# A gated cross-attention and expert block on one core: layer normalisation statistics of three groups at once, or group by group

## The chip, the cores and the metric

The kernel runs on one core of a Trainium2 chip. Time is the device time of one execution in microseconds; of several runs the median is given. TensorE is called PE, VectorE DVE, ScalarE ACT, GpSimd POOL and SyncE SP, as in the profile.

## The reference

x holds 64 sequences of 64 tokens with 256 features (4096 tokens in all), the context 64 x 64 rows of 128.

```python
x = x + tanh(g_xattn) * xattn(layernorm(x), ctx)      # 16 heads of 128, 8 key/value heads
x = x + tanh(g_ffn) * experts(layernorm(x))           # 8 experts, the best 2 per token, inner size 352

def layernorm(x, eps=1e-5):
    m, v = mean(x, -1), var(x, -1)
    return (x - m) / sqrt(v + eps)
```

What the change touches is the first of the two layer normalisations, ahead of the attention.

## The kernel before

Tokens are cut into 32 tiles of 128 and these into G = 8 groups of J = 4 tiles (512 tokens). The attention's weights are folded first (M = Wq Wk, N = Wv Wo), and then the attention runs in 32 turns, u = 4g + q: turn u does quarter q (four heads) of group g. Each engine has its own written-out list of instructions, in which turn follows turn; semaphores join the lists. Nothing is scheduled by a tool, so an instruction can't start before the one ahead of it in its engine's list.

PE's list in turn u: `scores(u)` (L1321, 48 products); `x_m(u + 1)` (L1301, 24 products, into four PSUM banks); a first part of `project(u - 2)` (L1339); in quarter 2 the transposes of the next group's normalised x (L1255); `probs_t(u - 1)`, the transposes of the probabilities (L1353); the rest of `project(u - 2)`; `head_outputs(u - 1)` (L1369), in two halves. In quarter 0 of the groups from 2 on, the routing of an earlier group puts `route_positions` (L553 to L558) ahead of `head_outputs`, and the second half waits for a semaphore that `route_places` gives on DVE.

Three waits in this list matter here. `x_m(u + 1)` writes the banks that held the head outputs, so for each bank it waits until `outputs_low(u - 2)` (DVE, L1032) has read them. `probs_t(u - 1)` waits for `normalise_probs(u - 1)` (POOL, L779, one multiplication of 128 x 1024). The second half of `head_outputs` waits for `route_places` as said.

DVE's list in turn u, in this order: `masked_max(u)` (L1013, L1019); the low half of the first pair of heads of `xm` (L1004); routing steps in quarter 0, experts' maxima in quarters 0 and 1; the low half of the second pair (L1004); `normalise(g + 1)` in quarter 1 (L933, the normalised x of the next group); in quarter 0 `route_places` (L565, L567); `row_inverse(u)` (L1026), a reciprocal that waits for ACT's exponentials (L854) and releases POOL's L779; `outputs_low(u - 1)` (L1032, four of them, one a bank, each after ACT's `outputs_high`, L868).

The layer normalisation of group g needs three things. `token_stats` on DVE: per tile one BATCH_NORM_STATS2 (L941) and one BATCH_NORM_AGGREGATE (L944), then for the set as a whole variance + eps, a seed for 1/sqrt by a shift and a subtraction, and -v/2 (L948 to L951). `first_newton` on POOL: three Newton steps of four small operations (L765) and one last multiplication (L768), each waiting for the one before it. Then `normalise` on DVE, which waits for the set that its group is in. The sets are a table:

```python
LN_SETS = ((0,), (1,), (2, 3, 4), (5, 6, 7))
```

Set 0 is taken before the turns and set 1 in turn 1. Sets 2 and 3 are taken in the third and fourth turn (u = 2 and 3): in DVE's list set 2 stands ahead of `row_inverse(2)` and set 3 behind `row_inverse(3)`, both ahead of that turn's `outputs_low`. On POOL `first_newton(u)` stands in turns 1, 2 and 3 behind `normalise_probs(u - 1)`. In turn 2 it also stands behind the all-reduce over partitions of the context's maximum (L790) and a memset (L791).

After the turns comes the expert part: 78 tiles of rows, from a table that DVE works out, with PE's L1606 to L1637.

Of the kernel before, what the change touches and what calls it, by code (L numbers as in the profile page):

```python
# [17 lines left out]
def bass_flamingo_gated_block(  # L18
# [20 lines left out]
    H = wq_t.shape[0] // P  # L39
    KV = wk_t.shape[0] // P  # L40
    E, _, GU = w_gu_t.shape
    F = GU // 2
    KC = D // P
    TILES = B * T // P
    J = 4
    G = TILES // J
# [21 lines left out]
    with es:  # L68
# [59 lines left out]
        assert ctx_at + TILES * C <= E * EW  # L128
        ctx_all = stage[:, ctx_at:ctx_at + TILES * C]

        LN_SETS = ((0,), (1,), (2, 3, 4), (5, 6, 7))

        def ln_set(g):

            return [g in one for one in LN_SETS].index(True)

# [503 lines left out]
        def expert_split(pool, e, i):  # L640

            first, n, which = pieces[i]
            if i == 0:
                pool.wait_ge(s_fch, FCH * (e + 1))
            full = ew32[:, e, first:first + n]
            hi = ew16[:, e, 2 * first:2 * first + n]
            lo = ew16[:, e, 2 * first + n:2 * (first + n)]
            tmp = split_tmp[:, 0:n]
            steps = ((tmp, full, f_scale[:, e, which:which + 1].to_broadcast([P, n]), ALU.mult), (hi, tmp, c_one[:].to_broadcast([P, n]), ALU.mult), (lo, tmp, hi, ALU.subtract))
            for k, (out, a, b, op) in enumerate(steps):  # L650
                pool.tensor_tensor(out, a, b, op).then_inc(s_fsp, 1)
                pool.wait_ge(s_fsp, 9 * e + 3 * i + k + 1)
# [8 lines left out]
        with nc.Block() as block:  # L661
# [61 lines left out]
            def _(pool):  # L723
# [32 lines left out]
                def first_newton(n):  # L756

                    tiles = slice(LN_SETS[n][0] * J, (LN_SETS[n][-1] + 1) * J)
                    cols = slice(0, len(LN_SETS[n]) * J)
                    v, t, y = nwt[:, 0, tiles], nwt[:, 1, tiles], rstd[:, tiles]  # L760
                    pool.wait_ge(s_lnseed, n + 1)
                    k = NW * n
                    for _ in range(3):
                        for o, a, b, op in ((t, y, y, ALU.mult), (t, t, v, ALU.mult), (t, t, c_1p5[:, cols], ALU.add), (y, y, t, ALU.mult)):
                            pool.tensor_tensor(o, a, b, op).then_inc(s_lnn, 1)  # L765
                            k += 1
                            pool.wait_ge(s_lnn, k)
                    pool.tensor_tensor(y, y, c_ln[:, cols], ALU.mult).then_inc(s_lnr, 1)  # L768
# [12 lines left out]
                for u in range(Q * G + 1):  # L781
                    g, q = u // Q, u % Q
                    if u >= 1:
                        normalise_probs(u - 1)
                    if u == 2:
                        pool.wait_ge(s_nprod, NNB)
                        pool.wait_ge(s_wmxp, 1)
                        pool.memset(ew32[:, 0:E // 2, NGU + 2 * D:EW], 0.0).then_inc(s_pad, 1)
                        pool.wait_ge(s_cmxp, 1)
                        pool.partition_all_reduce(cmx_all[:], cmx_own[:], P, bass.bass_isa.ReduceOp.max).then_inc(s_cmxb, 1)  # L790
                        pool.memset(ew32[:, E // 2:E, NGU + 2 * D:EW], 0.0).then_inc(s_pad, 1)  # L791
                    if 1 <= u <= 3:
                        first_newton(u)
                    if q == 1 and g == 1:
                        expert_split(pool, 0, 0)
                    if q == 1 and g >= 2:
                        route_scatter(pool, g - 2)
                    if q == 2 and g >= 1:
                        route_newton(pool, g - 1)
                    if q == 2 and g == 1:  # L800
                        expert_split(pool, 0, 1)
                    if q == 3 and g == 1:
                        expert_split(pool, 0, 2)
                    if q == 3 and g >= 1:
                        expert_split(pool, g, 0)
                    if q == 3 and g >= 2:
                        expert_split(pool, g, 1)
                    if q == 0 and g == 2:
                        expert_split(pool, g - 1, 1)
                    if q == 0 and g >= 2:  # L810
                        expert_split(pool, g - 1, 2)

                route_scatter(pool, G - 2)
                route_newton(pool, G - 1)
# [103 lines left out]
            def _(dve):  # L918
                chain = [0]

                def step(ins):
                    link(dve, s_dve, chain, ins)
# [117 lines left out]

                token_stats(LN_SETS[0])
                normalise(0)
# [66 lines left out]
                for u in range(Q * G):  # L1109
                    g, q = u // Q, u % Q  # L1110
# [5 lines left out]
                    if u == 1:  # L1116
                        token_stats(LN_SETS[1])

# [35 lines left out]
                        xt_low(g + 1)  # L1154
                    if q == 2 and g >= 1:
                        route_rows_first(dve, g - 1)
                    if u == 2:
                        token_stats(LN_SETS[2])
                    if q == 3 and g >= 1:
                        route_low(dve, g - 1)  # L1160
                        route_shift(dve, g - 1)
# [11 lines left out]
                    if q == 2 and g >= 1:  # L1173
                        expert_scale(dve, g)
                    if u == 3:
                        token_stats(LN_SETS[3])
                        step(dve.tensor_scalar(consts[:, 2:3], inv_of[:, 0:1], inv_of[:, 4:5], SCORES_SCALE, ALU.mult, ALU.mult))
                    if u >= 1:
                        outputs_low(u - 1)
# [524 lines left out]
```

## Time and profile before

| | us |
|---|---|
| runs, median of 3 | 906.48 (904.0 to 910.63) |
| the profiled execution | 905.69 |
| its span, first to last instruction | 903.9 |
| PE busy | 795.4 (88%) |
| DVE busy | 633.1 (70%) |
| ACT busy | 461.0 (51%) |
| POOL busy | 394.4 (44%) |

Busy time counts instructions of an engine, not its waits for semaphores. Times in the rows are microseconds from the span's start. "PEclk" is the clock that TensorE was granted as a share of 2.4 GHz; 0.50 is 1.2 GHz. A timeline row gives start and length of a run of like instructions (x says how many), and in brackets how long the engine was idle before it and what ended that. Spans on POOL are rough.

### The profile page before, as it was taken

The page shows a single profiled execution, that of the slowest core. Times are in us where ns is not written, and L with a number is a line of the kernel's source. Part 1 is how long each engine was busy: PE and PEld are TensorE (multiplying, and loading weights), DVE is VectorE, ACT ScalarE, POOL GpSimd, SP SyncE. Part 2 cuts the span into 40 slices and gives each one's busy share as a digit, 9 for nine tenths or more (in the row PEclk, how much of TensorE's full clock was granted, in tenths as well). Part 3 has the DMA queues.
Part 4 walks back from the last instruction along what each step waited for, and adds up shares of the span by engine and source line. Part 5 has one row for each costly group of instructions (what it writes and reads, how often), then busy time and mean ns, then how long its engine had stood idle before and what let it go on. Part 6 is the DMA issues. An engine that isn't in the chain of part 4 may idle for free. (4 is left out here: it accounts for less than half of the span.)

```text
span 903.9 us, 21002 instructions
## 1 busy us (share of the span) xinstructions
PE 795.4 (88%) x7117; PEld 591.5 (65%) x7118; DVE 633.1 (70%) x1315; ACT 461.0 (51%) x1533; POOL 394.4 (44%) x468
## 2 busy tenths in 40 slices
PE   4787899799999999999999988403999999999995
PEld 4355577567676777767677767301777777777774
DVE  5878879788878879788789775363555555555553
ACT  1485476567675867767676754101333333333331
POOL 2011324464654455345546545440444444444444
PEclk9799899899999999999999998755999999999998
DMA  8908311011021020030120110242244443444431
GB/s 273 292 1 268 118 33 30 2 40 65 2 69 36 2 98 7 2 103 2 40 66 1 37 48 1 71 122 65 49 80 70 76 73 66 70 70 73 74 68 20
DMA packets 58779, 60.59 MB, mean 67 GB/s; under 512 B 8912, under 2 KB 52560, under 8 KB 58704
## 3 DMA queue, kind: packets, MB, share of 16 engines
q1 hardware_dynamic: 41824, 41.13, 16.0%
q0 software_dynamic: 14304, 16.87, 10.7%
q10 hardware_dynamic: 2576, 1.60, 0.7%
q8 instruction: 46, 0.75, 0.4%
q14 instruction: 29, 0.24, 0.1%
HBM read 36.28 MB, written 25.13 MB: 68 GB/s over the span
## 5 line engine op out<-in xcount | busy, mean ns | idle before, releaser
L1497 POOL DMA_INDIRECT out<-big x78 | 121.1, 1552 | 167.2 <-DVE big L1559 157.2
L1339 PE MATMUL banks<-mn,big 128*128 128x256 f16 x1536 | 181.5, 276 | 8.2 <-DVE big L1032 8.2
L1301 PE MATMUL banks<-xt_hi,mn 128*128 128x512 f16 x512 | 164.2, 393 | 21.5 <-DVE big L1032 15.9
L854 ACT ACTIVATE big<-big,nmax 128x64 f32<-128x64 f32 x512 | 170.1, 337 | 8.6 <-DVE nmax L1019 8.6
L1339 PEld LDWEIGHTS banks<-mn,big 128*128 128x128 f16 x1536 | 151.8, 99 | 34.0 <-issue 9.0
L1613 PE MATMUL banks<-big 128*128 x936 | 166.9, 315 | 3.5 <-DVE big L1551 3.5
L1527 ACT ACTIVATE big<-banks,t_sc 128x352 f32<-128x352 f32 x78 | 43.2, 554 | 168.3 <-PE banks L1613 168.2
L842 ACT ACTIVATE big<-banks 128x1024 f16<-128x1024 f32 x64 | 64.9, 1014 | 120.7 <-PE banks L1301 120.7
L1555 DVE TENSOR_TENSOR big<-banks,big 128x384 f16<-128x384 f32 x78 | 43.5, 558 | 106.3 <-ACT big L1521 106.3
L1613 PEld LDWEIGHTS banks<-big 128*128 128x128 f16 x936 | 91.0, 98 | 41.0 <-issue 4.8
L779 POOL TENSOR_TENSOR big<-big,rinv 128x1024 f32<-128x1024 f32 x32 | 60.9, 1903 | 129.0 <-DVE rinv L1026 128.5
L1301 PEld LDWEIGHTS banks<-xt_hi,mn 128*128 128x128 f16 x512 | 51.6, 101 | 84.1 <-issue 21.4
L1301 PE MATMUL banks<-xt_lo,mn 128*128 128x512 f16 x256 | 100.7, 393 | 0.0
L854 ACT ACTIVATION_READ_ACCUMULATOR big<-big,nmax 128x1 f32 x512 | 97.6, 191 | 0.0
L1004 DVE SCALAR_TENSOR_TENSOR big<-banks,big 128x512 f16<-128x512 f32 x128 | 82.1, 684 | 18.6 <-ACT big L842 17.2
L1631 PE MATMUL banks<-big 128*128 x702 | 89.5, 273 | 4.4 <-DVE big L1555 2.9
L1032 DVE TENSOR_TENSOR big<-banks,big 128x512 f16<-128x512 f32 x128 | 79.3, 682 | 18.8 <-ACT big L868 18.3
L868 ACT ACTIVATE big<-banks 128x512 f16<-128x512 f32 x128 | 66.0, 601 | 36.5 <-PE banks L1369 35.9
L1631 PEld LDWEIGHTS banks<-big 128*128 128x128 f16 x702 | 66.8, 98 | 23.5 <-issue 11.0
L591 POOL DMA_INDIRECT expert_rows<-big,slot x64 | 64.0, 1000 | 19.3 <-issue 17.1
L1369 PE MATMUL banks<-big,ctx_s 64*128 64x256 f32 x512 | 64.7, 392 | 6.9 <-DVE big L1004 3.7
L1369 PEld LDWEIGHTS banks<-big,ctx_s 64*128 64x128 f32 x512 | 46.9, 188 | 15.9 <-issue 6.9
(197 smaller groups left out, 1249.4 us busy)
## 6 DMA issues: line engine op xcount, KB each, us to landing
big<-expert_rows SPq DMA_DIRECT2D x78, 129.0 KB, 2.1
big<-in_w_gu_t SPq DMA_DIRECT2D x8, 704.0 KB, 7.2
out<-x_res SPq DMA_DIRECT2D x8, 512.0 KB, 3.0
x_res<-in_x SPq DMA_DIRECT2D x7, 512.0 KB, 8.5
big<-in_wq_t SPq DMA_DIRECT2D x4, 512.0 KB, 11.0
ctx_t_s<-in_ctx_t SPq DMA_DIRECT2D x8, 256.0 KB, 2.8
ctx_s<-in_ctx SPq DMA_DIRECT2D x8, 256.0 KB, 3.4
big<-in_wo SPq DMA_DIRECT2D x1, 2048.0 KB, 14.7
```

Of the source, the lines that this page charges most:

```text
L591: pool.indirect_dma_start(rows_dram, bass.IndirectOffsetOnAxis(ap=slot[:, j, c:c + 1], axis=0), row[c][:, j, :], None).then_inc(s_scat, 16)
L842: act.activation(xm[0][:, pair], pair_by_batch(pair), ACT.Copy, scale=XM_SCALE).then_inc(s_xma, 1)
L854: e = act.activation(one, one, ACT.Exp, bias=nmax[:, i:i + 1], accum_out=rsum[:, i:i + 1])
L868: act.activation(o_view(o_hi, bank), by_head(bank), ACT.Copy).then_inc(s_oh, 1)
L1004: dve.scalar_tensor_tensor(out=xm[1][:, pair, c], in0=by_batch(2 * pair + c), scalar=XM_SCALE, in1=xm[0][:, pair, c], op0=ALU.mult, op1=AL ...
L1032: dve.tensor_tensor(o_view(o_lo, bank), by_head(bank), o_view(o_hi, bank), ALU.subtract).then_inc(s_ol, 1)
L1301: mm = pe.matmul(xo_ps[:, hh, :], w[:, kc, h, :], r[:, kc, :], start=(n == 0), stop=(n == 3 * KC - 1))
L1339: mm = pe.matmul(acc[:, j, :], o[:, hh, j * P:(j + 1) * P], w[:, h, :], start=(h == 0 and n == 0 and j % 2 == 0), stop=(h == H - 1 and n = ...
L1369: mm = pe.matmul(xo_ps[:, 2 * half + b2, jj * 256:(jj + 1) * 256], ctx_s[g % 2][rows, j, :], pt[rows, j, :, :], start=True, stop=True)
L1497: pool.indirect_dma_start(out_rows, bass.IndirectOffsetOnAxis(ap=xg[i][:, D + 1:D + 2].bitcast(I32), axis=0), ys[i], None, bounds_check=B ...
L1613: mm = pe.matmul(ps[:, 0:F], xh[i % 2][:, kc, :], w_gu[:, e, kc, w, half * F:(half + 1) * F].rearrange("p a f -> p (a f)"), start=(n == 0) ...
L1631: mm = pe.matmul(y_ps[:, 0:D], ih[i % 2][:, c, :], w_dn[:, e, w, c, :].rearrange("p a d -> p (a d)"), start=(n == 0), stop=(n == 3 * NF - 1))
```

## The change

The table becomes one set per group. Groups 0 and 1 keep their places (before the turns, and turn 1). Group g + 1, for g = 1 to 6, is now taken in turn u = 4g, quarter 0 of the group before it: on DVE behind the second pair's L1004 and ahead of `route_places` and `row_inverse`, on POOL at the end of the turn's list. The calls in turns 2 and 3 are gone. Operations per tile are the same; the closing steps of a set (four on DVE, thirteen on POOL) are done eight times instead of four, on 4 columns instead of 4 or 12.

```diff
--- before.py
+++ after.py
@@ -128,7 +128,7 @@
         assert ctx_at + TILES * C <= E * EW
         ctx_all = stage[:, ctx_at:ctx_at + TILES * C]
 
-        LN_SETS = ((0,), (1,), (2, 3, 4), (5, 6, 7))
+        LN_SETS = tuple((g,) for g in range(G))
 
         def ln_set(g):
 
@@ -789,8 +789,8 @@
                         pool.wait_ge(s_cmxp, 1)
                         pool.partition_all_reduce(cmx_all[:], cmx_own[:], P, bass.bass_isa.ReduceOp.max).then_inc(s_cmxb, 1)
                         pool.memset(ew32[:, E // 2:E, NGU + 2 * D:EW], 0.0).then_inc(s_pad, 1)
-                    if 1 <= u <= 3:
-                        first_newton(u)
+                    if u == 1:
+                        first_newton(1)
                     if q == 1 and g == 1:
                         expert_split(pool, 0, 0)
                     if q == 1 and g >= 2:
@@ -809,6 +809,8 @@
                         expert_split(pool, g - 1, 1)
                     if q == 0 and g >= 2:
                         expert_split(pool, g - 1, 2)
+                    if q == 0 and 1 <= g < G - 1:
+                        first_newton(g + 1)
 
                 route_scatter(pool, G - 2)
                 route_newton(pool, G - 1)
@@ -1154,8 +1156,8 @@
                         xt_low(g + 1)
                     if q == 2 and g >= 1:
                         route_rows_first(dve, g - 1)
-                    if u == 2:
-                        token_stats(LN_SETS[2])
+                    if q == 0 and 1 <= g < G - 1:
+                        token_stats(LN_SETS[g + 1])
                     if q == 3 and g >= 1:
                         route_low(dve, g - 1)
                         route_shift(dve, g - 1)
@@ -1173,7 +1175,6 @@
                     if q == 2 and g >= 1:
                         expert_scale(dve, g)
                     if u == 3:
-                        token_stats(LN_SETS[3])
                         step(dve.tensor_scalar(consts[:, 2:3], inv_of[:, 0:1], inv_of[:, 4:5], SCORES_SCALE, ALU.mult, ALU.mult))
                     if u >= 1:
                         outputs_low(u - 1)
```

DVE's list from turn 2 to turn 4, before. L1150 and L956 close the work of turn 2, the rows with stats, mean_var, nwt and rstd are the set of groups 2 to 4, and L1032 is `outputs_low(1)`:

```order
L1150 TENSOR_REDUCE cmx_own<-big 128x1
L956 TENSOR_TENSOR xt_lo<-banks,xt_hi 128x1024
L941 BN_STATS stats<-x_res 128x6 x4
L944 BN_AGGR mean_var<-stats 128x2 x4
L941 BN_STATS stats<-x_res 128x6 x4
L944 BN_AGGR mean_var<-stats 128x2 x4
L941 BN_STATS stats<-x_res 128x6 x4
L944 BN_AGGR mean_var<-stats 128x2 x4
L948 TENSOR_SCALAR nwt<-mean_var 128x12
L949 TENSOR_SCALAR rstd<-nwt 128x12
L950 TENSOR_SCALAR nwt<-nwt 128x12
L951 TENSOR_SCALAR rstd<-rstd 128x12
L1026 RECIPROCAL rinv<-rsum 128x16
L1032 TENSOR_TENSOR big<-banks,big 128x4x2x64 x4
```

DVE's list at the same place, after (DVE's own lines are 2 higher there):

```order
L1152 TENSOR_REDUCE cmx_own<-big 128x1
L958 TENSOR_TENSOR xt_lo<-banks,xt_hi 128x1024
L1028 RECIPROCAL rinv<-rsum 128x16
L1034 TENSOR_TENSOR big<-banks,big 128x4x2x64 x4
L1015 SCALAR_TENSOR_TENSOR big<-banks,consts,mask_b 128x1024
L1021 TENSOR_REDUCE nmax<-big 128x16
L1006 SCALAR_TENSOR_TENSOR big<-banks,big 128x8x64 x2
```

The set between L956 and the reciprocal is gone; `outputs_low(1)` follows the reciprocal as before.

DVE's list in turn 8, before: the end of the routing's choice, the second pair of `xm`, then `route_places` and the reciprocal.

```order
L544 TENSOR_TENSOR oh<-key,best 128x4x8
L1004 SCALAR_TENSOR_TENSOR big<-banks,big 128x8x64 x2
L565 TENSOR_TENSOR pos<-banks,count 128x64
L567 TENSOR_TENSOR count<-banks,count 128x16
L1026 RECIPROCAL rinv<-rsum 128x16
L1032 TENSOR_TENSOR big<-banks,big 128x4x2x64 x4
```

The same place, after:

```order
L544 TENSOR_TENSOR oh<-key,best 128x4x8
L1006 SCALAR_TENSOR_TENSOR big<-banks,big 128x8x64 x2
L943 BN_STATS stats<-x_res 128x6 x4
L946 BN_AGGR mean_var<-stats 128x2 x4
L950 TENSOR_SCALAR nwt<-mean_var 128x4
L951 TENSOR_SCALAR rstd<-nwt 128x4
L952 TENSOR_SCALAR nwt<-nwt 128x4
L953 TENSOR_SCALAR rstd<-rstd 128x4
L565 TENSOR_TENSOR pos<-banks,count 128x64
L567 TENSOR_TENSOR count<-banks,count 128x16
L1028 RECIPROCAL rinv<-rsum 128x16
L1034 TENSOR_TENSOR big<-banks,big 128x4x2x64 x4
```

The statistics of one group now stand between the second pair and L565. Turns 12, 16, 20 and 24 read alike.

POOL's list from the end of turn 2, before. The ISA rows without a tile load POOL's code, the one with cmx_all is the all-reduce:

```order
L790 ISA cmx_all<-cmx_own 128x1
L791 MEMSET big 128x4x256
L765 ISA
L765 TENSOR_TENSOR nwt<-rstd 128x12
L765 TENSOR_TENSOR nwt<-nwt 128x12
L765 TENSOR_TENSOR nwt<-nwt,c_1p 128x12
L765 TENSOR_TENSOR rstd<-rstd,nwt 128x12
```

The same place, after:

```order
L790 ISA cmx_all<-cmx_own 128x1
L791 MEMSET big 128x4x256
L779 ISA
L779 TENSOR_TENSOR big<-big,rinv 128x1024 x2
L765 TENSOR_TENSOR nwt<-rstd 128x4
L765 TENSOR_TENSOR nwt<-nwt 128x4
L765 TENSOR_TENSOR nwt<-nwt,c_1p 128x4
L765 TENSOR_TENSOR rstd<-rstd,nwt 128x4
```

`normalise_probs` of turns 2 and 3 (L779, x2) now come straight behind the memset, and the Newton chain of group 2 behind both.

## Rows read from the trace of the kernel before

**Rows 1.** Turns 3, 4, 5, 8, 12: length, busy per engine, clock, DMA

```profile
85.39:105.09 19.70, 16.40 (x146) 11.03 (x145) 17.37 (x54) 10.30 (x40) 4.58 (x14) 0.91 0.67 220
105.09:124.86 19.77, 16.47 (x147) 11.15 (x145) 14.06 (x35) 10.32 (x40) 6.32 (x15) 0.91 0.06 5
124.86:139.59 14.73, 14.73 (x147) 10.70 (x145) 13.93 (x24) 10.31 (x40) 5.57 (x5) 1.00 0.17 45
...
180.18:196.03 15.85, 15.09 (x154) 10.97 (x153) 13.23 (x29) 10.31 (x40) 10.45 (x8) 1.00 0.01 2
...
243.51:258.42 14.91, 14.91 (x154) 11.04 (x153) 10.87 (x29) 10.30 (x40) 6.29 (x5) 1.00 0.00 1
```

**Rows 2.** Waits, PE, 85 to 125 us: total, times, longest

```profile
PE banks L1301 <- DVE big L1032: 6.4, 2, 3.3
```

**Rows 3.** Timeline, DVE: start, length, instruction, idle before it and its releaser

```profile
60.34 1.39 DVE L941 BATCH_NORM_STATS2 stats<-x_res 128x6 f32<-128x256 f32 x4
...
62.67 0.16 DVE L951 TENSOR_SCALAR rstd<-rstd 128x4 int32<-128x4 int32 x1
...
83.28 1.39 DVE L941 BATCH_NORM_STATS2 stats<-x_res 128x6 f32<-128x256 f32 x4
...
89.10 0.25 DVE L1026 RECIPROCAL rinv<-rsum 128x16 f32<-128x16 f32 x1
...
122.80 0.25 DVE L1026 RECIPROCAL rinv<-rsum 128x16 f32<-128x16 f32 x1 [2.55 <-ACT big L854]
```

**Rows 4.** Timeline, PE, turns 2, 3 and 5

```profile
83.46 2.00 PE L1369 MATMUL banks<-big,ctx_s 64*128 64x256 f32 x16 [1.92 <-issue]
...
98.21 0.98 PE L1353 MATMUL banks<-ident,big 128*128 128x128 f32 x7 [0.23 <-POOL big L779]
...
126.27 0.38 PE L1301 MATMUL banks<-xt_hi,mn 128*128 128x512 f16 x1
...
132.76 0.49 PE L1353 MATMUL banks<-ident,big 128*128 128x128 f32 x3
```

**Rows 5.** Stretches around two waits: columns as in rows 1

```profile
90.00:93.00 3.00, 2.97 (x8) 1.12 (x9) 2.96 (x5) 0.00 (x0) 0.29 (x2) 0.55 1.03 341
...
83.40:87.00 3.60, 3.50 (x64) 3.08 (x64) 3.53 (x17) 2.06 (x4) 0.24 (x1) 1.00 1.04 328
```

**Rows 6.** Timeline, ACT, end of turn 2

```profile
84.63 2.06 ACT L868 ACTIVATE big<-banks 128x512 f16<-128x512 f32 x4 [3.28 <-PE banks L1369]
```

**Rows 7.** Timeline, POOL, turns 2 and 3

```profile
82.62 1.02 POOL L791 MEMSET big<- 128x1024 f32 x1
92.64 0.20 POOL L765 TENSOR_TENSOR nwt<-rstd 128x12 f32<-128x12 f32 x1 [8.99 <-issue]
...
96.25 1.90 POOL L779 TENSOR_TENSOR big<-big,rinv 128x1024 f32<-128x1024 f32 x1
```

**Rows 8.** Timeline, DVE and PE, turns 8 and 12

```profile
192.46 1.29 DVE L1004 SCALAR_TENSOR_TENSOR big<-banks,big 128x512 f16<-128x512 f32 x2 [0.15 <-DVE oh L544]
194.21 0.23 DVE L565 TENSOR_TENSOR pos<-banks,count 128x64 f32<-128x64 f32 x1 [0.46 <-PE banks L558]
...
194.10 2.00 PE L1369 MATMUL banks<-big,ctx_s 64*128 64x256 f32 x16
...
253.43 1.29 DVE L1004 SCALAR_TENSOR_TENSOR big<-banks,big 128x512 f16<-128x512 f32 x2
256.60 0.22 DVE L565 TENSOR_TENSOR pos<-banks,count 128x64 f32<-128x64 f32 x1 [1.88 <-PE banks L558]
...
257.25 0.25 DVE L1026 RECIPROCAL rinv<-rsum 128x16 f32<-128x16 f32 x1 [0.22 <-DVE count L567]
...
256.49 2.00 PE L1369 MATMUL banks<-big,ctx_s 64*128 64x256 f32 x16
```

**Rows 9.** Timeline, PE's transposes and POOL's scaling, turn 13

```profile
266.32 0.93 PE L1353 MATMUL banks<-ident,big 128*128 128x128 f32 x7
...
271.44 1.90 POOL L779 TENSOR_TENSOR big<-big,rinv 128x1024 f32<-128x1024 f32 x1
```

## The prediction

> **What bounds the kernel now.** I read the profile in this order: the busy times of the 32 attention turns one by one, who waited for whom on TensorE (PE), then the DVE, PE, ACT and POOL timelines around the places where PE waited. Turns are numbered u = 0 to 31 and run from one scores product to the next; turn u handles quarter q = u mod 4 of group g = u div 4.
>
> In a quiet turn PE is busy all the time: turn 5 lasts 14.73 us with 14.73 us of PE work, turn 12 lasts 14.91 with 14.91 [rows 1]. Turns 3 and 4 stand out: 19.70 and 19.77 us, with a mean granted clock of 0.91 [rows 1]. So time on DVE, ACT or POOL counts only where it makes PE wait. In the stretch of these two turns PE waits 6.4 us in two pieces, the longer (turn 4's) 3.3, the other 3.1, at the products of `x_m` (L1301), for `outputs_low` (L1032) on DVE [rows 2]. In DVE's order the statistics stand ahead of it in both turns before these: the first three-group set runs from 83.28 to 89.10, and only then come the reciprocal and `outputs_low` [rows 3]. After such a wait the clock is low: in the stretch from 90 to 93 us, just behind the first wait, the mean grant was 0.55, so most of it ran at the lower level, 1.2 GHz [rows 5].
>
> **Part 1, turn 3.** Taken out of DVE's turn 2: 12 BATCH_NORM_STATS2, 12 aggregates, 4 small operations, 5.8 us (83.28 to 89.10) [rows 3]. `outputs_low` is then no longer late through DVE. What is late next is ACT's high half, which starts at 84.63 [rows 6]; DVE follows it by 0.6 us a bank, so the first bank is split at about 85.9. PE starts turn 3 at 85.39 [rows 1], and 1.41 us later wants `x_m` (126.27 less 124.86 in turn 5 [rows 1, 4]), at 86.80. So the wait of 3.1 us goes, and the slow clock with it.
> The next thing PE asks for are the normalised probabilities, for the transposes of L1353. In turn 5 these come 7.90 us after the turn's start (132.76 less 124.86), hence at 93.29 here. They need POOL's L779 of turn 2. Before, that stood behind the twelve-column Newton chain (92.64 to 96.25) and ended at about 98.16, so PE started at 98.21 [rows 4, 7]. The chain is gone from this place, but POOL did nothing between 83.64 and 92.64, though the seed was there at 89.1; the view calls these 9.0 us "issue" [rows 7]. They follow the all-reduce over partitions and lie where the DMA engines are full with the experts' weights. I take it that POOL was not ready to compute before 92.64, whatever the instruction. Then L779 runs 92.64 to 94.54, PE waits 1.3 us and starts L1353 at 94.6. The rest of the turn takes 6.88 us as before (98.21 to 105.09 [rows 1, 4]): turn 3 ends at 101.5 and not at 105.09, **a gain of 3.6 us**. Bounds of this term: 5.0 if POOL is ready at once (turn 3 is then a plain 14.73), 2.0 if the 1.3 us wait lowers the clock and costs what the clock costs elsewhere (turn 4 is 5.04 us too long [rows 1], 3.3 of it waiting [rows 2], so 1.7 of it clock).
> The Trainium skill, "GPSIMD Engine Reference", section 2.1, says the first call to freshly loaded POOL code pays about 6 us of loading, with no instruction of its own in the profile. The row shows 9.0 us, with full DMA queues. By the page's 6 us POOL would be ready at about 89.7, PE would not wait, and the term would be 5.0 and not 3.6: that is the first rival below.
>
> **Part 2, turn 4.** Taken out of DVE's turn 3 are again 5.8 us ahead of `outputs_low`; out of POOL's, a chain of 3.6 us. With nothing late, turn 4 is a plain turn: 19.77 less 14.73, **a gain of 5.0 us**. Added to DVE's turn 4 are the statistics of group 2, 4 + 4 + 4 instructions, 60.34 to 62.83 in the one place where a single group is done now [rows 3]: 2.4 to 2.5 us. What hides them: in turn 4 as it was, DVE stood idle for 2.55 us ahead of the reciprocal at 122.80, just where they go in, waiting for ACT's exponentials, which follow PE and not DVE [rows 3]. Bounds: 5.0, or 2.6 if all of the 2.4 shows on PE. I take 5.0, since 2.4 fits into 2.55. Turns 5, 6 and 7 follow at an unchanged distance, since nothing in their lists changes.
>
> **Part 3, the single groups.** Groups 3 to 7 are now done in turns 8, 12, 16, 20 and 24, on DVE between `xm_low` and `route_places`. Behind the added 2.4 us queue L565, L567 and a semaphore that PE wants before the second half of its head outputs (L1369).
> Turn 12 (and 16, 20, 24, whose rows repeat it): the statistics start at about 254.63, 1.2 after the `xm_low` pair at 253.43, and end at 257.04. L565 started at 256.60 after 1.88 us idle, so that idle time hides all but 0.44 us. Its result is out 0.65 after its start (257.25), now 257.7; PE wants it about 1.0 after L1369's start at 256.49, at 257.5 [rows 8]. That is 0.2 us late; with signalling I take 0.3, four times: **a loss of 1.2** (bounds 0 and 4 x 2.4 = 9.6; I stay near the row's 0.2).
> Turn 8: here the routing steps on DVE run late, `xm_low` ends at 193.75 and PE has already waited 0.76 for it. The statistics start at 193.7 and end at 196.1; L565 moves from 194.21 to 196.1, its result to 196.75, and PE wants it at 194.10 + 1.0 = 195.1 [rows 8]. **A loss of 1.7** (bounds 0.8 and 3.3, this being 1.7 more if the wait lowers the clock; a wait of 1.92 us at 83.46 was followed by a stretch at clock 1.00 [rows 4, 5], so I leave that out).
> POOL: the chain of 13 small steps takes 3.6 us (92.64 to 96.25 [rows 7]) and stands ahead of L779 in turns 8, 12 and so on. In turn 12: seed at 257.1, chain to 260.8, L779 to 262.7; PE asks at 266.32 [rows 9]. 3.6 us to spare. The row scatter behind it, with the next L779 at its end, goes from 271.44 to about 274.7, against PE's need some 14.7 us after 266.32. Nothing on PE. The `normalise` of the next group comes a full turn after its seed. SP's queue has no instruction moved. In all POOL gets 4 more chains (52 instructions) and DVE 16 more small ones; the bn work is the same.
>
> **Sum.** -3.6 - 5.0 + 1.7 + 1.2 = -5.7 us. The profiled execution took 905.69 us with a span of 903.9 (1.8 around it); it becomes 900.0. That execution lies 0.8 below the median of the runs, 906.48, so the forecast for a median is 900.8, 0.6% less.
>
> **Rivals.**
> 1. *POOL is ready early, or the added waits hide.* PE doesn't wait in turn 3 (+1.4 of gain) and L565's signal is just in time in the four turns (+1.2): -8.3, 898.2. For: the seed was there at 89.1 and work began 3.5 us after it, so the idle time might hang on the arrival. Against: 9 us idle with a filled DMA.
> 2. *The wait is not removed but handed on.* With the statistics gone, turns 3 and 4 stay long because ACT's or POOL's chain is what PE waits for, say the POOL wait costs 1.3 plus 1.7 of clock and turn 4 gains only 2.6: -2.0 - 2.6 + 2.9 = -1.7, 904.8. For: 9 us of POOL idle that I can't explain. Against: turn 5 with the same ACT and DVE work has no wait.
> 3. *Slower.* DVE is so full at `route_places` in turns 8, 12, 16, 20, 24 that the 2.4 us go to PE each time and each wait lowers the clock for 1.5 more: 5 x 3.9 = 19.5 against 8.6 gained, +10.9, 917.4. It decides once DVE's idle time ahead of L565 is under 0.6 us in turn 12. Against: it is 1.88 [rows 8]. In turn 8, where it is 0.46, the case holds for one turn and is in the sum.
> 4. *The change doesn't do what it says*, since PE never waited for these statistics but for something that ends with them: 906. Against: DVE goes from the statistics to `outputs_low` without a gap.
>
> **Chances.** Forecast 0.55, rival 1 0.20, rival 2 0.14, rival 3 0.06, rival 4 0.05. A measurement of this kernel tells about 1% from no change, 9 us. The forecast lies within that; only rival 1 with some help from the spread of runs (904.0 to 910.63) gets beyond: faster 0.15, within 1% 0.78, slower 0.07. Range: from rival 1 less about 2, 896, to rival 2 and 4 partly, 906.
>
> **What would show it.** Right: turns 3 and 4 of about 16.1 and 14.7 us, no wait for L1032 there, one of 1.3 us at L1353 for POOL with L779 starting near 92.6; turn 8 at 17.5 with a wait inside L1369; turns 12, 16, 20, 24 at 15.2; turns 5 to 7 unchanged. Wrong: L779 starting long before 92.6 (rival 1), a clock under 0.95 in turn 3 or 8, or turns 12 to 24 longer than 16 us.

## Result and profile after

| | before | after |
|---|---|---|
| runs, median of 9 each | 907.27 us (904.0 to 910.63) | 901.39 us (899.3 to 903.83) |
| the profiled execution | 905.69 us | 901.73 us |
| its span | 903.9 us | 899.9 us |

The ratio after / before is 0.993, with a 95% interval of 0.991 to 0.995: 5.9 us less by the medians, 4.5 to 8.2 by the interval. The turns of the profile after, by the same view as [rows 1] (length, then busy time of PE, PE's weight loads, DVE, ACT and POOL, granted clock, DMA share, GB/s): turns 3, 4, 5, 7, 8, 12 and 20.

```profile
86.42:102.38 15.96, 14.94 (x147) 10.66 (x145) 12.72 (x26) 10.30 (x40) 3.62 (x2) 1.00 0.80 269
102.38:117.11 14.73, 14.73 (x147) 10.70 (x145) 12.36 (x26) 10.31 (x40) 1.75 (x9) 1.00 0.08 3
117.11:131.83 14.72, 14.72 (x146) 10.70 (x145) 13.92 (x24) 10.30 (x40) 8.26 (x11) 1.00 0.22 48
147.43:171.88 24.45, 18.11 (x179) 12.76 (x177) 18.84 (x33) 12.41 (x43) 12.54 (x9) 0.86 0.00 1
171.88:189.36 17.48, 15.36 (x154) 10.88 (x153) 15.97 (x42) 10.64 (x40) 10.66 (x12) 1.00 0.01 2
236.81:251.93 15.12, 15.12 (x154) 10.96 (x153) 13.24 (x41) 10.52 (x40) 6.53 (x9) 1.00 0.01 3
361.97:377.44 15.47, 15.18 (x154) 10.96 (x152) 13.59 (x42) 10.64 (x40) 6.51 (x9) 1.00 0.01 2
```

| turn | before | forecast | after |
|---|---|---|---|
| 3 | 19.70 | 16.1 | 15.96 |
| 4 | 19.77 | 14.7 | 14.73 |
| 5, 6 | 14.73, 15.60 | unchanged | 14.73, 15.60 |
| 7 | 24.99 | unchanged | 24.45 |
| 8 | 15.85 | 17.5 | 17.48 |
| 12, 16, 24 | 14.92 each | 15.2 each | 15.12 each |
| 20 | 14.92 | 15.2 | 15.47 |

Turn 7 before, which stood in no row so far:

```profile
155.19:180.18 24.99, 18.63 (x178) 12.82 (x177) 18.85 (x33) 12.39 (x43) 12.55 (x9) 0.86 0.00 1
```

Over turns 3 to 30 (from the start of turn 3 to that of turn 31) the two executions differ by 452.09 - 445.43 = 6.7 us. Their spans differ by only 4.0, since the parts that the change leaves alone took longer in the profiled execution after: from the start of the span to that of turn 3, 86.42 us against 85.39 (turn 1 took 15.06 us against 14.05, at a mean clock of 0.86 against 0.94), and from turn 31 on 368.06 against 366.38.

In DVE's order, `outputs_low(1)` in turn 2 now follows the reciprocal without statistics between, and single-group statistics stand in turn 4. The rows answer to [rows 3]:

```profile
84.30 0.24 DVE L1028 RECIPROCAL rinv<-rsum 128x16 f32<-128x16 f32 x1
86.28 2.48 DVE L1034 TENSOR_TENSOR big<-banks,big 128x512 f16<-128x512 f32 x4 [1.74 <-ACT big L870]
...
112.42 1.39 DVE L943 BATCH_NORM_STATS2 stats<-x_res 128x6 f32<-128x256 f32 x4
...
115.12 0.25 DVE L1028 RECIPROCAL rinv<-rsum 128x16 f32<-128x16 f32 x1 [0.21 <-ACT big L856]
```

The reciprocal came at 84.30 where it had come at 89.10, and `outputs_low` (L1034 now) started at 86.28, behind ACT's high half, which [rows 6] had put next in line. In turn 4 the statistics go in at 112.42, and of the 2.55 us that DVE had stood idle there, 0.21 are left ahead of the reciprocal at 115.12. In that place they cost nothing.

POOL, as in [rows 7], and PE, as in [rows 4]:

```profile
83.65 1.02 POOL L791 MEMSET big<- 128x1024 f32 x1
93.55 1.89 POOL L779 TENSOR_TENSOR big<-big,rinv 128x1024 f32<-128x1024 f32 x1 [8.88 <-issue]
```

```profile
84.48 1.78 PE L1370 MATMUL banks<-big,ctx_s 64*128 64x256 f32 x14 [1.92 <-issue]
...
95.50 1.09 PE L1354 MATMUL banks<-ident,big 128*128 128x128 f32 x8 [1.02 <-POOL big L779]
```

POOL stood idle for 8.88 us behind the memset, as before (8.99), though what it needed now, the reciprocal, had been there since 84.5. L779 (`normalise_probs`) began at 93.55, PE waited 1.02 us for it, and turn 3 kept a clock of 1.00.

Turn 8, as in [rows 8]. DVE:

```profile
185.36 1.39 DVE L943 BATCH_NORM_STATS2 stats<-x_res 128x6 f32<-128x256 f32 x4
...
187.76 0.22 DVE L565 TENSOR_TENSOR pos<-banks,count 128x64 f32<-128x64 f32 x1
```

PE:

```profile
185.79 1.13 PE L1370 MATMUL banks<-big,ctx_s 64*128 64x256 f32 x8
188.29 1.14 PE L1370 MATMUL banks<-big,ctx_s 64*128 64x256 f32 x8 [1.37 <-DVEq L569]
```

L565 (`route_places`) starts with no idle time ahead of it, right behind the last step of the set, at 187.76. The second half of PE's head outputs waits 1.37 us for the semaphore that comes with it ("DVEq L569" in the row). In turn 12 the head outputs stay in one piece, stretched from 2.00 to 2.20 us.

### The profile page after: what moved, and what is told of

Read it like the earlier page. It is cut to its first block and busy times, and to the rows that moved or that the text cites. A ratio compares the mean times of both kernels' runs of the same rounds, so it can differ in the third digit from the quotient of the medians.

```text
span 899.9 us, 21070 instructions
## 1 busy us (share of the span) xinstructions
PE 792.4 (88%) x7117; PEld 590.6 (66%) x7118; DVE 636.4 (71%) x1331; ACT 461.9 (51%) x1533; POOL 403.5 (45%) x520
## 5 line engine op out<-in xcount | busy, mean ns | idle before, releaser
L1302 PE MATMUL banks<-xt_hi,mn 128*128 128x512 f16 x512 | 160.5, 385 | 15.1 <-DVE big L1034 9.4
L779 POOL TENSOR_TENSOR big<-big,rinv 128x1024 f32<-128x1024 f32 x32 | 60.9, 1903 | 94.9 <-DVE rinv L1028 85.9
L1302 PEld LDWEIGHTS banks<-xt_hi,mn 128*128 128x128 f16 x512 | 50.8, 99 | 74.7 <-issue 13.5
L1302 PE MATMUL banks<-xt_lo,mn 128*128 128x512 f16 x256 | 98.8, 386 | 0.0
L1034 DVE TENSOR_TENSOR big<-banks,big 128x512 f16<-128x512 f32 x128 | 79.5, 682 | 19.8 <-ACT big L870 19.2
L1370 PE MATMUL banks<-big,ctx_s 64*128 64x256 f32 x512 | 66.9, 399 | 8.5 <-DVE big L1006 3.7
```

The lines of the kernel that those rows point to most:

```text
L1034: dve.tensor_tensor(o_view(o_lo, bank), by_head(bank), o_view(o_hi, bank), ALU.subtract).then_inc(s_ol, 1)
L1302: mm = pe.matmul(xo_ps[:, hh, :], w[:, kc, h, :], r[:, kc, :], start=(n == 0), stop=(n == 3 * KC - 1))
L1370: mm = pe.matmul(xo_ps[:, 2 * half + b2, jj * 256:(jj + 1) * 256], ctx_s[g % 2][rows, j, :], pt[rows, j, :, :], start=True, stop=True)
```

## Experiments

In the diffs, "-" is the kernel that the edit starts from: the changed one, but for two that start from the kernel before, where that is said. Ratios are to the kernel before in the same call; where none is given, there was one run, and its turns are what counts.

**1. The set of groups 2 to 4 back in turn 2 (set2_back).** Groups 5, 6 and 7 stay single, in turns 16, 20 and 24. POOL's Newton chains move with their sets, here and in run 2.

```diff
-        LN_SETS = tuple((g,) for g in range(G))
+        LN_SETS = ((0,), (1,), (2, 3, 4), (5,), (6,), (7,))
...
-                    if q == 0 and 1 <= g < G - 1:
-                        token_stats(LN_SETS[g + 1])
+                    if u == 2:
+                        token_stats(LN_SETS[2])
+                    if q == 0 and 4 <= g < G - 1:
+                        token_stats(LN_SETS[g - 1])
```

> The changed kernel with groups 2 to 4 again taken as one set in turn 2, groups 5, 6 and 7 singly in turns 16, 20 and 24. If the two stalls are separate and each is its own set's doing: turn 3 back at 19.7 us with a 3.1 us wait for outputs_low, turn 4 at 14.7, turns 8 and 12 as in the kernel before (15.85 and 14.9), turns 16, 20 and 24 at 15.1 to 15.5; together about 4.4 us under the kernel before (ratio 0.995). Rival: the stalls hang together (a late turn 3 makes turn 4 late too): turn 4 stays above 17 us and the ratio is 1.00.

901.71 us, ratio 0.9941 (0.9917 to 0.9966). Turn 3 took 20.80 us, 1.1 more than in the kernel before, turn 4 14.73, turn 8 15.86 and turn 12 14.92. PE's waits in turn 3 (in total, times, longest):

```profile
PE banks L1356 <- POOL big L779: 3.1, 1, 3.1
PE banks L1304 <- DVE big L1034: 1.5, 1, 1.5
```

The set costs turn 3 4.8 us (20.80 against 15.96), but not as one wait: `outputs_low` is late by 1.5, and L779, behind the Newton chain of the same set, by 3.1 more. In the kernel before the first of these waits had been 3.1 and the second 0.23 ([rows 2, 4]); here PE came to turn 3 on the lower clock, of which run 3 tells, and so asked later for `x_m`. That the turn is 1.1 us longer than in the kernel before is POOL's doing: it was idle for 9.77 us behind the memset and not 8.99, its chain and L779 took longer too, and PE's transposes began at 99.39 and not at 98.21. The single sets that this kernel no longer has give back 1.6 us in turn 8 and 0.2 in turn 12. So undoing this one set costs 3.0 us by turns 3, 8 and 12. The times are too coarse for that: the ratios, 0.9941 here and 0.993 for the changed kernel, have intervals that overlap.

**2. A three-group set back in turn 3 (set3_back).** It is (5, 6, 7); groups 2, 3 and 4 are single, in turns 4, 8 and 12.

```diff
-        LN_SETS = tuple((g,) for g in range(G))
+        LN_SETS = ((0,), (1,), (5, 6, 7), (2,), (3,), (4,))
...
                     if u == 3:
+                        token_stats(LN_SETS[2])
```

> The changed kernel with groups 5 to 7 again taken as one set in turn 3, groups 2, 3 and 4 singly in turns 4, 8 and 12. Separate stalls: turn 3 at 16.0 us, turn 4 at 19.8, turn 8 at 17.5, turn 12 at 15.1, turns 16 to 24 at 14.9; together about 1.9 us under the kernel before (ratio 0.998). Rival (the single groups' cost depends on how many were done before, or hangs on POOL's chains): turn 8 or 12 differ from those of the changed kernel by more than 0.3 us.

904.85 us, ratio 0.9985 (0.9969 to 1.0). Turn 4 was 19.75 us again; turn 3 (15.83), 8 (17.50) and 12 (15.13) were as in the changed kernel, 16, 20 and 24 at 14.92.

```profile
PE banks L1305 <- DVE big L1036: 3.3, 1, 3.3
```

One wait of 3.3 us for `outputs_low`; the mean granted clock of that turn fell to 0.91, as in [rows 1]. This is turn 4 of the kernel before, brought back by the one set, and most of the gain went with it.

**3. POOL's idle time with quiet DMA queues (weights_late).** SP holds back the experts' weights until the probabilities of turn 2 are normalised.

```diff
+                sp.wait_ge(s_pn, 3)
```

> The changed kernel, but SP starts the experts' weight loads only once POOL has scaled the probabilities of turn 2, so the DMA queues are quiet while POOL is idle behind the all-reduce. If the 8.9 us of idle POOL is code loading that shares the DMA with the weights: the idle time falls to 6 us or less, POOL's L779 of turn 2 starts before 91.5, and turn 3 loses its 1.0 us wait (14.9 us). Rival, a fixed time: 8.9 us idle as before, L779 ends after the 93.3 + 1.0 at which PE asks, turn 3 stays 16.0. Turns 5 and after may be longer, since the maxima's own small transfers now queue behind the weights.

902.01 us. POOL's rows:

```profile
82.29 1.02 POOL L792 MEMSET big<- 128x1024 f32 x1
90.02 1.89 POOL L780 TENSOR_TENSOR big<-big,rinv 128x1024 f32<-128x1024 f32 x1 [6.71 <-issue]
```

The idle time fell from 8.88 to 6.71 us, which lies between the two theories. In the ten kernels with the weights in the queues in which POOL did not wait for the seed there (before and after among them), it was 8.52 to 9.77. So some 2 us hang on the queues; what POOL does in the rest is not shown. PE no longer waited for L779. Turn 3 was 15.74 us all the same, for another reason. Windows: two stretches behind the 1.92 us wait ahead of the head outputs in turn 2 (the wait of [rows 4]), and turn 3.

```profile
83.10:86.60 3.50, 3.47 (x35) 2.83 (x36) 1.65 (x4) 1.98 (x4) 0.21 (x1) 0.69 0.00 0
86.40:88.00 1.60, 1.60 (x37) 1.60 (x35) 1.22 (x2) 0.39 (x1) 0.00 (x0) 0.54 0.04 10
85.60:101.34 15.74, 15.74 (x146) 11.71 (x145) 10.70 (x26) 10.07 (x39) 3.62 (x2) 0.93 0.55 176
```

The same wait in the changed kernel left the clock at 1.00:

```profile
84.00:88.00 4.00, 3.52 (x65) 3.14 (x66) 2.26 (x5) 2.07 (x4) 0.67 (x1) 1.00 0.74 212
```

So one and the same wait is followed by full clock in one kernel and by 0.69 and then 0.54 in another. The lower clock can be read off the products themselves, which take 2.00 us for 16 in the kernel before [rows 4]. Here they are in this run, and in set2_back:

```profile
83.13 2.53 PE L1371 MATMUL banks<-big,ctx_s 64*128 64x256 f32 x16 [1.92 <-issue]
```

```profile
83.03 2.51 PE L1372 MATMUL banks<-big,ctx_s 64*128 64x256 f32 x16 [1.92 <-issue]
```

At 2.5 us for the same 16 products, part of them ran on the lower clock in both. In sets_behind (run 4) they took 2.75 us; in the other nine of the twelve kernels, 2.00. This run also made turn 5 2.8 us and turn 6 0.9 longer: DVE waited 3.4 us in turn 5 for a transfer of the experts' maxima, which now starts behind the weights in the queues.

**4. Both three-group sets behind `outputs_low` (sets_behind), from the kernel before.**

```diff
-                    if u == 2:
-                        token_stats(LN_SETS[2])
...
-                        token_stats(LN_SETS[3])
...
                     if u >= 1:
                         outputs_low(u - 1)
+                    if 2 <= u <= 3:
+                        token_stats(LN_SETS[u])
```

> The kernel before, with both three-group sets behind outputs_low instead of ahead of it, in the same turns 2 and 3. If it is only their place ahead of outputs_low that costs: turns 3 and 4 together 31 to 32 us instead of 39.5. If it is the 5.8 us of DVE work in one turn that costs wherever it stands: x_m no longer waits, but the masked maximum and what follows it (exponentials, xm low halves) come 5 us late and PE waits for those, at L1369 or L1353; turns 3 and 4 together stay at 36 us or more.

914.71 us: turns 3 and 4 took 23.02 and 23.66, 7.2 us more than before and not less. The second theory had 36 us or more, but by another path. PE no longer waited for `outputs_low`, but 10.5 us in two waits for L779. POOL's rows:

```profile
93.47 0.21 POOL L765 TENSOR_TENSOR nwt<-rstd 128x12 f32<-128x12 f32 x1 [10.45 <-DVE rstd L951]
...
97.09 1.90 POOL L779 TENSOR_TENSOR big<-big,rinv 128x1024 f32<-128x1024 f32 x1
```

The Newton chain waits for its seed, which now comes at 93.4 and not at 89.1, and L779 stands behind the chain in POOL's list, though it needs nothing of it. PE waited later in the turn than before, 4.65 us in turn 3 and 5.88 in turn 4, and ran at the lower clock behind it. It had also come to turn 3 on the lower clock (run 3), so not all of the 7.2 us need be the waits' doing. Just behind the first of them:

```profile
99.00:104.00 5.00, 4.95 (x23) 3.98 (x24) 3.98 (x11) 3.46 (x15) 0.00 (x0) 0.50 0.02 5
```

**5. The same, with the Newton chains one turn later and behind `normalise_probs` (chain_later), from the kernel before.**

```diff
-                    if 1 <= u <= 3:
-                        first_newton(u)
+                    if u in (1, 3, 4):
+                        first_newton(max(1, u - 1))
```

> sets_behind, with POOL's Newton chains of the two three-group sets one turn later, behind normalise_probs instead of ahead of it. If the waits of 4.7 and 5.9 us at L1352 in sets_behind came from L779 standing in POOL's queue behind a chain that waited for the late seed: these waits go, and turns 3 and 4 together fall from 46.7 us to under 37; what is left over 31.5 us is the price of the 5.8 us of DVE work itself, as a wait for the xm low halves at L1368. Rival (PE waits for exponentials that are late through the late masked maximum): turns 3 and 4 stay above 42 us.

904.28 us. The waits for L779 are gone, so the order of POOL's list had caused them. Turns 3 and 4 took 19.84 and 17.72 us, 37.6 together (expected were under 37), against 39.5 before and 30.7 after. PE's waits in them:

```profile
PE banks L1352 <- DVE big L1013: 4.1, 2, 2.6
PE banks L1368 <- DVE big L1004: 1.8, 2, 1.2
```

Behind `outputs_low`, the 5.8 us push back the masked maxima (L1013) of the next turn; ACT's exponentials wait 12.1 us in total for those. PE waits for L1013 itself two times, since its transposes (L1352) write the banks that L1013 reads, and for the low halves of `xm` (L1004) two times. With three groups at once neither place was free: ahead of `outputs_low` the two sets cost 8.8 us, behind it 6.9. A single group fits into turn 4.

**6. The statistics done twice where a single group is done (bn_twice).** The first time's result is written again by the second.

```diff
-                        token_stats(LN_SETS[g + 1])
+                        token_stats(LN_SETS[g + 1], 2)
```

> The changed kernel with each single group's BATCH_NORM_STATS2 and AGGREGATE done twice in turns 4, 8, 12, 16, 20, 24: 1.8 us more of DVE work at the same places. If DVE's idle time is what hid the first 2.4 us and is used up: turn 12, 16 and 24 at 16.8 to 16.9 us (15.1 + 1.75), turn 8 at 19.2 or more, turn 4 still 14.7 (its only followers, outputs_low and POOL's scaling, have 1.6 us and more to spare), together 7 to 9 us over the changed kernel. Rival (the cost is a fixed one of the wait itself, not of DVE's time): turns 12 to 24 stay near 15.1. A lower clock after the longer wait would show as turn 8 above 20.

914.35 us. The added work is 1.39 + 0.38 = 1.8 us a turn. Turn 4 stayed at 14.73. PE waited 3.2 us in turn 8 and 1.79 in each of turns 12, 16, 20 and 24. Turns 8, 12 and 16:

```profile
171.76:192.05 20.29, 16.30 (x154) 11.37 (x153) 18.21 (x50) 10.64 (x40) 11.36 (x16) 0.94 0.01 2
241.49:259.08 17.59, 15.80 (x154) 11.21 (x152) 15.85 (x50) 10.65 (x40) 6.95 (x12) 0.96 0.01 2
307.47:324.45 16.98, 15.19 (x154) 10.96 (x153) 15.41 (x50) 10.64 (x40) 6.52 (x9) 1.00 0.01 3
```

PE's rows in turn 12, inside the head outputs, and in turn 16:

```profile
257.40 1.75 PE L1373 MATMUL banks<-big,ctx_s 64*128 64x256 f32 x8 [1.79 <-DVEq L569]
...
323.38 1.13 PE L1373 MATMUL banks<-big,ctx_s 64*128 64x256 f32 x8 [1.79 <-DVEq L569]
```

In turn 12 the eight products behind the wait take 1.75 us, in turn 16 1.13. Turn 16 grew by 1.9 us, the added work itself: DVE has nothing left to hide it in. Turn 12 has the same wait and grew by 2.47, at clock 0.96, and turn 13 by 0.94, at 0.93. Turn 24 did likewise (17.85, and 15.43 in turn 25, both at 0.95), turn 20 did not (16.98, at 1.00). The expected 16.8 to 16.9 us held for the turns that kept the clock. Turn 8, with its wait of 3.2 us, was 20.29 us, at 0.94, and turn 9 16.73. So a wait of 1.8 us lowered the clock in two of four turns with the same work.

**7. The work moved into DVE's idle time (gaps).** The statistics (L943, L946) stay ahead of `route_places`; the four closing steps, now `token_seed`, go behind the reciprocal. Group 3's whole set goes to turn 7, ahead of `route_shift`.

```diff
+                def token_seed(groups):
...
+                        if g == 1:
+                            token_stats(LN_SETS[3])
+                            token_seed(LN_SETS[3])
                         route_shift(dve, g - 1)
...
                     row_inverse(u)
+                    if q == 0 and g in (1, 3, 4, 5, 6):
+                        token_seed(LN_SETS[g + 1])
```

> The changed kernel with the statistics laid into DVE's idle times: group 3's set in turn 7 ahead of route_shift (2.9 us idle there), for the other groups the bn work ahead of route_places (1.88 us idle, 1.84 us of work) and the four closing steps behind row_inverse (0.8 us idle, 0.57 us of work). If what the single groups cost is only their reach beyond the idle time: turns 8, 12, 16, 20, 24 at 15.9, 14.9 to 15.0 each, 2.5 us under the changed kernel, ratio to the kernel before 0.990. Rival (the cost comes with any work there, or turn 7 pays): turn 7 grows by 1 us or more, or turns 12 to 24 stay at 15.1.

898.38 us, ratio 0.9914 (0.9884 to 0.9944). Turns 12, 16, 20 and 24 are 14.92 us again: taking the four small steps (0.6 us, 249.77 to 250.33 in turn 12) out from in front of L565 removed their whole cost. Turn 8 was expected at 15.9 and was still 17.12, with a wait of 2.0 us at L553, where it had been 0.8. DVE's and POOL's rows in it:

```profile
179.27 1.12 DVE L541 TENSOR_TENSOR key<-rt,big 128x32 f32<-128x32 f32 x1
...
180.87 1.12 DVE L544 TENSOR_TENSOR oh<-key,best 128x32 f16<-128x32 f32 x1
...
182.47 1.20 DVE L541 TENSOR_TENSOR key<-rt,big 128x32 f32<-128x32 f32 x1
```

```profile
178.82 1.52 POOL L651 TENSOR_TENSOR big<-big,f_scale 128x768 f32<-128x768 f32 x1
180.42 1.52 POOL L651 TENSOR_TENSOR big<-big,c_one 128x768 f16<-128x768 f32 x1
182.02 1.60 POOL L651 TENSOR_TENSOR big<-big 128x768 f16<-128x768 f32 x1
```

Three steps that take 0.19 us when POOL is idle take 1.12, 1.12 and 1.20 beside POOL's splits of the experts' weights (L651). Each of them ends 0.05 us after the split that it met (the first at 180.39, the split at 180.34). In the changed kernel two such steps were held already (run 8 shows them). The Newton chain that was moved to turn 7 had pushed these splits 2.1 us later against the turn's start, deeper into DVE's routing steps. The cost of turn 8 left one place and came back in another.

**8. POOL's order in turns 6 to 8 (pool_order).** The statistics stay as in the changed kernel; a split goes ahead of `route_newton` in turn 6, another waits for the copies that it needs, and a third moves from turn 8 to 7.

```diff
+                    if q == 2 and g == 1:
+                        expert_split(pool, 0, 1)
                     if q == 2 and g >= 1:
                         route_newton(pool, g - 1)
-                    if q == 2 and g == 1:
-                        expert_split(pool, 0, 1)
                     if q == 3 and g == 1:
+                        pool.wait_ge(s_fch, FCH * 2)
                         expert_split(pool, 0, 2)
...
-                    if q == 3 and g >= 2:
+                    if q == 3 and g >= 1:
                         expert_split(pool, g, 1)
-                    if q == 0 and g == 2:
-                        expert_split(pool, g - 1, 1)
```

> The changed kernel with three of POOL's expert splits moved: the one of turn 6 ahead of the Newton chain, the one at the head of turn 7 behind a wait for DVE's scale steps, one of turn 8 into turn 7. If turn 7's long wait comes from DVE operations with operands in SBUF alone that stand still while POOL's splits run (L460 1.2 us each instead of 0.35, L622, L623, L625 1.3 to 1.8 instead of 0.2): turn 7 falls from 24.4 to about 17.2, turn 8 from 17.5 to about 15.2, ratio to the kernel before 0.983. Rival (turn 7 is long through the amount of DVE work): turn 7 stays above 22.

896.85 us, ratio 0.991 (0.9878 to 0.9942). Turn 8 took 15.13 us, its added cost gone but for the 0.2 us of the later turns, though the statistics stand where they stood. Two routing steps of turn 8, in the changed kernel and here:

```profile
178.99 1.37 DVE L525 TENSOR_TENSOR rt<-rt,bias_s 128x32 f32<-128x32 f32 x1
...
180.62 1.37 DVE L541 TENSOR_TENSOR key<-rt,big 128x32 f32<-128x32 f32 x1
```

```profile
175.57 0.19 DVE L525 TENSOR_TENSOR rt<-rt,bias_s 128x32 f32<-128x32 f32 x1
...
176.02 0.19 DVE L541 TENSOR_TENSOR key<-rt,big 128x32 f32<-128x32 f32 x1
```

The kernel before has the same two steps at 1.38 and 1.37. These 2.4 us are why DVE ran late in turn 8 and had only 0.46 us idle ahead of L565, where turn 12 has 1.88 ([rows 8]).

Turn 7 fell from 24.45 to 22.27 and not to about 17. By this the rival, which had it above 22, could still stand; run 10 decides. PE's waits in it:

```profile
PE banks L493 <- DVE big L485: 3.7, 1, 3.7
PE banks L1301 <- DVE big L1033: 0.7, 1, 0.7
```

Before the edit the one wait there was 6.3 us, at `x_m` (L1302). That is now 0.7, but 3.7 us at L493 (the router's products) took its place, for a DVE step (the scaling of the context) that meets the moved splits:

```profile
157.39 4.58 DVE L972 TENSOR_SCALAR ctx_s<-ctx_s,scale_of,mask_tok 128x128 f32<-128x128 f32 x4
```

**9. Both (gaps_pool_order),** with group 3 in turn 8 like the others.

```diff
+                    if q == 0 and 1 <= g < G - 1:
+                        token_seed(LN_SETS[g + 1])
```

> Both: POOL's splits moved, and for all single groups the bn work ahead of route_places and the closing steps behind row_inverse. If the two gains are independent: turn 7 17.2, turn 8 and turns 12 to 24 at 14.9 to 15.0, ratio to the kernel before 0.982, 1 us under pool_order alone. Rival: no better than pool_order.

893.75 us, ratio 0.9864 (0.9838 to 0.9891). Turns 12 to 24 were at 14.92, turn 7 at 22.65 (the 3.7 us wait again) and turn 8 at 15.88, where 14.9 to 15.0 were expected. PE had no wait in turn 8, but the last 3.4 us of turn 7 ran at clock 0.50 and turn 8 at 0.93.

**10. The splits spread so that none meets the context's steps (gaps_spread).** As 9, but a group's three splits go to its quarter 3, the next quarter 0 and the next quarter 2, in place of the last two standing close together.

```diff
                     if q == 2 and g >= 1:
+                        expert_split(pool, 0, 1) if g == 1 else expert_split(pool, g - 1, 2)
                         route_newton(pool, g - 1)
...
-                    if q == 3 and g >= 2:
+                    if q == 3 and g == G - 1:
                         expert_split(pool, g, 1)
-                    if q == 0 and g == 2:
+                    if q == 0 and 2 <= g <= G - 1:
                         expert_split(pool, g - 1, 1)
-                    if q == 0 and g >= 2:
+                    if q == 0 and g == G:
                         expert_split(pool, g - 1, 2)
```

> gaps_pool_order, with POOL's splits of the experts from 1 on spread further: at most one in each quarter 0, one ahead of the Newton chain of quarter 2, and one (in turn 7 two) in quarter 3. If what is left of turn 7's length (22.7 us, of it 3.7 waiting for route_low) comes from DVE's context steps L964, L966, L973 standing still beside the third split: turn 7 falls to about 18 us, the others stay, ratio to the kernel before 0.981 to 0.982. Rival (route_low is late through the amount of DVE work): turn 7 stays above 21.5 us and the ratio at 0.986.

889.15 us (888.23 to 889.77) against 906.23 in the same call, ratio 0.9812 (0.9783 to 0.9841): the fastest version, 17 us below the kernel before. Turns 7 and 8:

```profile
146.07:163.46 17.39, 16.51 (x179) 12.26 (x177) 15.35 (x27) 12.42 (x43) 10.71 (x8) 1.00 0.00 1
163.46:178.37 14.91, 14.91 (x154) 10.96 (x153) 12.99 (x41) 10.30 (x40) 5.27 (x5) 1.00 0.01 3
```

Two DVE steps of the stretch, the first at the end of turn 6:

```profile
143.16 1.38 DVE L460 TENSOR_SCALAR big<-x_res,mv,y 128x256 f32<-128x256 f32 x4 [1.41 <-POOL y L453]
...
157.27 1.10 DVE L976 TENSOR_SCALAR ctx_s<-ctx_s,scale_of,mask_tok 128x128 f32<-128x128 f32 x4
```

The first, L460, takes 1.38 us here; in the changed kernel it took 4.70:

```profile
144.43 4.70 DVE L460 TENSOR_SCALAR big<-x_res,mv,y 128x256 f32<-128x256 f32 x4 [1.33 <-POOL y L453]
```

The second is the one that took 4.58 us in pool_order; here it is 1.10. DVE has as many steps in turn 7 as in run 8 (27) but is busy for 15.35 us and not 19.24. So it was the held steps, and not the amount of work, that made the turn long. What it gave back: `x_m` in turns 11, 15, 19, 23 and 27 waits 0.9 to 1.4 us instead of 0.6, so these are 17.2 to 17.7 us long instead of 17.15.

## Why the prediction came out as it did

**Turn 3** was forecast at -3.6 and gave -3.7. Its step "POOL was not ready to compute before 92.64, whatever the instruction" held: with another instruction next in line, whose input had come some 9 us earlier, the idle time was 8.88 us. This also rules out that the idle time hung on the seed's arrival, the argument for the first rival. PE's wait was 1.02 and not 1.3 us. What POOL does in that time stayed open in the prediction and is not shown by the runs. By the Trainium skill, "GPSIMD Engine Reference", section 2.1, the first use of freshly loaded POOL code pays about 6 us of loading. Run 3 comes near that with the DMA queues quiet, at 6.71 us; with the queues full of weights the rows show 8.88 and 8.99.

**Turn 4** was forecast at -5.0 and gave -5.0. Run 2 shows the mechanism by itself: the set alone brings the turn back to 19.75. That the added 2.4 us of group 2's statistics fit into the idle time ahead of the reciprocal came out with 0.21 us to spare.

**Turn 8** was forecast at +1.7 and gave +1.6, by the wait inside the head outputs that the text had named. Why the routing steps "run late" there it did not say: run 8 shows two of them held beside POOL's splits, and without that the same statistics cost turn 8 no more than turn 12. **Turns 12 to 24** were forecast at +0.3 each, +1.2 in all; they gave 0.20, 0.20, 0.55 and 0.20, 1.15 in all. Turn 20's is larger, since there the second pair of `xm` waited 0.50 us for a routing step, so that the statistics began later against PE. Why it waited is open: in run 1 the same turn with the same statistics took 15.13 us, in runs 3 and 8 15.48. Run 7 shows what these terms were: the closing steps ahead of L565.

**The sum.** The terms gave -5.7 and the medians -5.9. Agreement this close is partly luck, as the interval of the medians, 4.5 to 8.2 us, says. The touched turns in the profile gave -3.74 - 5.04 + 1.63 + 1.15 = -6.0. Turn 7 gave another -0.5, which was not forecast: the text said "turns 5, 6 and 7 follow at an unchanged distance". In the kernels that leave turn 7's work as it was it took between 24.30 and 25.48 us, so this may be how the two executions fell; it isn't settled.

**Where a step was wrong.** The text left the clock out of turn 8 on the ground that "a wait of 1.92 us at 83.46 was followed by a stretch at clock 1.00". As a rule for short waits this failed: in runs 1, 3 and 4 the same wait was followed by the lower clock, and in run 6 equal waits of 1.79 us lowered the clock in two turns of four. In the changed kernel turns 3 and 8 did keep 1.00, so the term came out right, but one row had not carried it: that part was luck.

**The rivals.** The second, that the wait is handed on, fell for this change: turn 4 was plain and turn 3 had only the small wait for POOL. Runs 1, 4 and 5 show it at work for other placements of the same statistics. The third (slower) needed DVE idle by less than 0.6 us ahead of L565 in turns 12 to 24; run 6 shows that its price was near, since each further us of DVE work there is paid in full. The fourth, that PE never waited for the statistics, fell with runs 1 and 2.

**Why the gain is small.** The two turns gave back 8.8 us; what turn 3 still has above a plain turn, 1.2 us, is mostly the wait for POOL. Of the 8.8 us, 2.8 went to turns 8 to 24, where the statistics stand ahead of a step that PE waits for. Turn 8 had 1.6 of these, and they went away when POOL's splits were moved (run 8). The larger loss of this stretch lay elsewhere, in turn 7, where DVE's steps run beside POOL's splits; run 10 took 7 us out of it.

## What to carry to other kernels

Where one engine's block of work delays another, cut it to the size of the idle times in front of steps whose input comes late for another reason, and put its closing steps behind the step that others wait for, not ahead of it. In lists with a fixed order, look also at what stands behind the moved step: a step that waits for its input holds back all that is queued, and a step moved a few us on POOL can land beside DVE steps that it slows. Read a forecast's clock term from several waits of the length in question, not from one.

## What the runs showed of the hardware

- POOL's idle time behind the all-reduce over partitions was 8.52 to 9.77 us in ten kernels with the experts' weights in the DMA queues (8.88 ahead of a large multiplication, 8.99 ahead of a small Newton step), and 6.71 us in one run with the queues quiet.
- DVE steps on SBUF operands were held beside POOL's large multiplications: L460 (four steps of 128 x 256) took 4.70 us against 1.38 without them, L972 4.58 against 1.10, L541 (128 x 32) 1.12 against 0.19. By the Trainium skill, "SBUF — State Buffer", section "Who interferes with whom", one SBUF port pair is shared by the two engines and held for a whole instruction by the one that issues first. The rows agree: a step of 0.19 us lost up to 1.2 beside an L651 of 1.5 to 1.6 us, and the held steps of run 7 ended 0.05 us after the split that held them.
- A PE wait of about 1.8 to 1.9 us was followed by a granted clock of 1.00 in some cases and a lower one in others, between kernels (behind the wait of 1.92 the 16 products took 2.00 us in nine kernels, 2.51 to 2.75 in three; the clock was 1.00 against 0.69 in the two whose rows are shown) and between turns of one kernel (1.00 and 0.96 as the mean of turns 16 and 12 in run 6).
